# One weight load for the three recurrent matmuls that share a state column block

### What is the reference?

```python
xW = jnp.einsum('ntd,dk->ntk', x, Wx) + b
def step(carry, xw_t):
    prev_h, prev_c = carry
    a = xw_t + prev_h @ Wh                 # (2, 512) @ (512, 2048)
    i, f, o = (jax.nn.sigmoid(a[:, n*Hdim:(n+1)*Hdim]) for n in range(3))
    g = jnp.tanh(a[:, 3*Hdim:])
    next_c = f * prev_c + i * g
    next_h = o * jnp.tanh(next_c)
    return (next_h, next_c), next_h
...
x = x + _L2_cond_ref(x, cond_1024, L2_cond_Wx, L2_cond_Wh, L2_cond_b)
x = x + _L3_cond_ref(x, cond_1024, L3_cond_Wx, L3_cond_Wh, L3_cond_b)
```

### What does the change do?

The loop over the weight parts `k` moves inside the loop over `s`. The three matmuls of one column tile with the same `(h, s)` have the same stationary state columns; the first one (`k == 0`) loads them, the other two are emitted without a weight load. The matmul is built by a new helper.

```diff
+def column_tile(nc, pe, out, stationary, moving, j, start, stop, load):
+    return pe.add_instruction(mybir.InstMatmult(
+        name=nc.get_next_instruction_name(), engine=mybir.EngineType.PE,
+        ins=[pe.lower_ap(moving), pe.lower_ap(stationary)], outs=[pe.lower_ap(out)],
+        start_tensor_calc=start, stop_tensor_calc=stop, tile_size=(P, C), tile_position=(0, C * j),
+        ldweights=None if load else False, bass_skip_group_check=True))
...
                     for h in range(NH):
-                        for k in range(PARTS):
-                            for s in range(NS):
+                        for s in range(NS):
+                            for k in range(PARTS):
                                 for j in range(NJ):
-                                    mm = pe.matmul(gates[l][C * j:C * j + SPAN, 0:NMS * C], placed(state[l], h, s),
-                                                   w[:, h, k, j, s, :],
-                                                   start=(h == 0 and k == 0 and s == 0),
-                                                   stop=(h == NH - 1 and k == PARTS - 1 and s == NS - 1),
-                                                   tile_position=(0, C * j), skip_group_check=True)
+                                    mm = column_tile(nc, pe, gates[l][C * j:C * j + SPAN, 0:NMS * C],
+                                                     placed(state[l], h, s), w[:, h, k, j, s, :], j,
+                                                     start=(h == 0 and k == 0 and s == 0),
+                                                     stop=(h == NH - 1 and k == PARTS - 1 and s == NS - 1),
+                                                     load=(k == 0))
```

### What did one profiled run look like?

The page is one execution under the profiler, slowest core; times in us unless marked ns, Lnnn a source line. Parts: engine busy times, 40 slices in busy tenths (PEclk is TensorE's granted clock), DMA queues, the critical chain, the costliest instruction groups (busy, mean ns, idle before and its releaser), DMA issues.

```text
span 12864.6 us, 944625 instructions
## 1 busy us (share of the span) xinstructions
PE 12406.5 (96%) x430200; PEld 11169.4 (87%) x430200; DVE 7526.6 (59%) x34080; ACT 3045.9 (24%) x20584; POOL 1416.0 (11%) x5241
## 2 busy tenths in 40 slices
PE   7799999999999999999999999999999999999997
PEld 4598898888898888899888888898898888888886
DVE  3265666656666656666656666666665656666664
ACT  0122222222222222222222222222222222222221
POOL 3011111111111111111111111111111111111110
PEclk8999999999999999999999999999999999999999
DMA  3100000000000000000000000000000000000000
GB/s 128 47 7 7 7 7 7 7 7 7 7 7 7 7 7 7 7 7 7 7 7 7 7 7 7 7 8 7 7 7 7 7 7 7 7 7 7 7 7 5
DMA packets 382628, 140.74 MB, mean 11 GB/s; under 512 B 355010, under 2 KB 363202, under 8 KB 378584
## 3 DMA queue, kind: packets, MB, share of 16 engines
q1 hardware_dynamic: 363612, 46.45, 2.3%
q10 hardware_dynamic: 12544, 25.17, 0.5%
q0 software_dynamic: 2432, 8.39, 0.2%
HBM read 63.08 MB, written 16.84 MB: 6 GB/s over the span
## 4 chain that ended last, share of the span: by engine, by line
PE 93%; issue 2%; DVE 1%; ACT 0%; DVEq 0%; POOLq 0%; POOL 0%
PE gates L733 86%; PE proj L753 7%; DVE gates_t L887 0%; DVE pre L892 0%; ACT tanh_c L803 0%; ACT sig L798 0%; DVE prod L899 0%; DVE state L913 0%; DVE state L910 0%; DVE state L906 0%; DVE gc L902 0%; ACT gc L799 0%; DVEq L898 0%; DVEq L886 0%; PE runused L762 0%
## 5 line engine op out<-in xcount | busy, mean ns | idle before, releaser
L733 PE MATMUL gates<-wh,state 128*12 128x256 bf16 x393216 | 11921.3, 273 | 323.9 <-issue 167.3
L733 PEld LDWEIGHTS gates<-wh,state 128*12 128x12 bf16 x393216 | 10237.0, 88 | 1384.9 <-issue 653.9
L887 DVE STREAM_TRANSPOSE gates_t<-gates 128x256 f32<-128x256 f32 x4096 | 1844.5, 450 | 2208.6 <-PE gates L733 2207.1
L798 ACT ACTIVATE sig<-pre 128x16 f32<-128x16 f32 x4096 | 887.8, 217 | 7683.7 <-DVE pre L892 7683.7
L892 DVE TENSOR_REDUCE pre<-gates_t 128x24 f32<-128x96 f32 x4096 | 1332.7, 325 | 140.8
L899 DVE TENSOR_TENSOR prod<-sig,gc 128x16 f32<-128x16 f32 x4096 | 719.6, 176 | 1117.8 <-ACT gc L799 989.7
L906 DVE TENSOR_TENSOR state<-sig,tanh_c 128x8 f32<-128x8 f32 x4096 | 690.0, 168 | 1127.5 <-ACT tanh_c L803 1127.5
L803 ACT ACTIVATE tanh_c<-gc 128x8 f32<-128x8 f32 x4096 | 858.0, 209 | 1702.7 <-DVE gc L902 1702.7
L814 POOL TENSOR_TENSOR x<-x1r,state 128x8 f32<-128x8 f32 x2048 | 435.7, 213 | 5557.9 <-DVE state L913 5557.9
L814 POOL TENSOR_TENSOR y<-x,state 128x8 f32<-128x8 f32 x2048 | 435.7, 213 | 5551.3 <-DVE state L913 5551.3
L753 PE MATMUL proj<-wx,x1p 128*32 128x128 f32 x16384 | 974.8, 274 | 21.5 <-PEq L667 12.1
(11 more groups left out here) (77 smaller groups left out, 1329.1 us busy)
## 6 DMA issues: line engine op xcount, KB each, us to landing
w<-in_w ACTq DMA_DIRECT2D x8, 2048.0 KB, 7.6
out<-y_rows SPq DMA_DIRECT2D x1024, 8.0 KB, 2.4
rows<-in_x SPq DMA_DIRECT2D x16, 512.0 KB, 4.6
x_t_all<-x_t ACTq DMA_DIRECT2D x8, 1024.0 KB, 6.0
x1p<-x_t_all SPq DMA_DIRECT2D x128, 64.0 KB, 3.1
x1r<-x_t_all SPq DMA_DIRECT2D x128, 64.0 KB, 2.6
wx<-in_Wh POOLq DMA_DIRECT2D x8, 512.0 KB, 4.6
wx<-in_Wh POOLq DMA_DIRECT2D x16, 256.0 KB, 5.0
```

What stands on the lines that cost most here:

```text
L733: mm = pe.matmul(gates[l][C * j:C * j + SPAN, 0:NMS * C], placed(state[l], h, s), w[:, h, k, j, s, :], start=(h == 0 and k == 0 and s == 0 ...
L798: act.activation(sig[l][:, 0:2 * HB], pre[l][:, 0:2 * HB], ACT.Sigmoid)
L887: dve.transpose(gates_t[l][:, :, NS * NB:], gates[l][:, 0:NMS * C].rearrange("p (m c) -> p m c", c=C)).then_inc(s["trans"], 1)
```

### How fast was the old version?

| what | value |
|---|---|
| median of three | 12876.11 us |
| profiled execution, its own time | 12866.52 us |
| its span | 12864.6 us |
| mean granted TensorE clock | 0.995 of full speed |
| TensorE matmul busy | 12406.5 us, 96% |
| TensorE weight load busy | 11169.4 us, 87% |
| VectorE busy | 7526.6 us, 59% |
| ScalarE busy | 3045.9 us, 24% |
| chain that ended last | PE 93%, issue 2%, VectorE 1% |
| first recurrent matmul in the chain | 453.26 us |
| one layer alone: last gates matmul to the next step's first | 562.63 to 565.26 us, 2.63 us |

### What happened to the run time?

Change in run time: -4.5%.

| | before | after |
|---|---|---|
| device time, median of 8 | 12875.84 us | 12295.16 us |
| range | 12856.77 to 12885.52 | 12293.21 to 12299.41 |
| ratio | | 0.9551, 95% interval 0.9541 to 0.9562 |
| span of the profiled execution | 12864.6 us | 12294.5 us |
| mean granted clock | 0.995 | 0.994 |

The account below looks back on a forecast made before the run. TensorE was taken to bound the kernel, with some 580 us of interruptions in its matmul stream. From 12,876 us, 320 us for fewer interruptions and 40 us for removed loads gave 12,516 us; predicted 12,510 us, range 12,200 to 12,870.

Parts of the forecast that it names:

- The stream runs dry between the blocks: In the stretch with both layers, TensorE's matmul stream is interrupted because its instructions arrive in blocks; some 580 us.
- 580 us of interruptions: In the window with both layers, 4020 steps at 2.84 us need 11,418 us but took 12,000; the rest is interruptions.
- 55% of the interruptions would go: TensorE instructions per step fall from 208 to 144, so interruptions of the matmul stream shrink by 320 us of 580.
- The loads lie under the matmuls: Recurrent weight loads, 88 ns against 273 ns per matmul, are hidden, so a step's 2.62 us should hardly move.
- 40 us for their removal: Recurrent matmuls of a layer step: removing 64 of 96 weight loads gains 0.01 us a step, 40 us in all.
- The state chain would not become the limit: The other layer's state chain takes 2.63 us of the 3.06 us between two steps of one layer, so it fits.
- A matmul that keeps its weights might start later (13,400 us): Rival: each of 64 matmuls a step without a load starts 2 ns later, 520 us in all; slower: chance 0.12.
- The interruptions might not come from the instruction count (12,870 us): Milder rival: fewer TensorE instructions leave the matmul stream's interruptions, and the time, unchanged; within 0.2%: chance 0.13.

### Why was the prediction right, and one term too small?

The prediction was 12,510 us, faster, with a range of 12,200 to 12,870 us; 12,295.16 us were measured. It forecast a gain of 366 us from 12,876, and 581 us came.

**Main cause.** The kernel before was slowed by the supply of TensorE's instructions. They arrive in blocks of 16384 bytes, 256 instructions; undisturbed, the matmul stream would have used one in 3.50 us, and it got one every 3.66 us on average. So the matmuls stood still 1345 times for more than 0.25 us, 549 us in all, and the gaps over 0.3 us ended 2.28 to 2.87 us behind the start of a fetch. With 64 loads fewer a step asks for a block in 5.05 us, and 6 such gaps are left, 17 us in all, five of them behind a branch, as before the change. That it is the number of instructions in a time, and not the loads, was shown directly: a kernel with the 32 recurrent loads a step of the changed one, whose instruction rate was filled up again with one-column matmuls, while the large ones were cut from 256 to 216 columns to keep the step at 2.85 us, took 13,185.27 us beside 13,174.65 us of the kernel before. The same one-column matmuls with all 256 columns, where a step takes 3.25 us and a block is asked for every 4.00 us, left no gaps but those at the branches. Loading for two of the three parts kept the whole gain, at 12,298.32 us.

**The stream runs dry between the blocks: right.** This was read from gaps that waited for nothing but issue, and from the size of the instruction queue's traffic. The same block size is in the Trainium skill, "Runtime: NRT & Kernel Launch", section "Instruction fetch mechanics", and every packet of TensorE's instruction queue in these traces has 16384 bytes. That section also calls the cost of crossing a block boundary mostly hidden. For the kernels that asked for a block in 4.00 us or more the traces agree; for the kernel before, with 549 us in such gaps, the measurement differs, and it decides.

**580 us of interruptions: right.** That was the window with both layers, 12,000 us, less 4020 steps of 2.84 us. The measured difference of the spans is 570.1 us.

**55% of the interruptions would go: the step that failed.** The prediction scaled them with the instruction count, 31%, and added something for the time that a fixed queue covers. But supply against demand is a threshold: once a block is asked for later than it can be there, nothing is lost. With two loads of three, a step of 176 instructions, 15% fewer than before, all of the gain was there already; 144 added nothing. The sign was at hand ahead of the change: even with the stream held up, 95% of the fetches of the kernel before began at most 4.10 us behind the one before, and 5.05 us asked afterwards is well clear of that. The term measured some 570 us instead of 320. The forecast gave 63% of the gain that came; the measured time lies in its range because the lower end, 12,200 us, left room for all interruptions to go.

**The loads lie under the matmuls: right, and 40 us for their removal was too much.** A step without interruption took 2.62 us for the recurrent matmuls with 96, 64 and 32 loads alike.

**The state chain would not become the limit: right.** Its 2.63 us fit in the 3.06 us between two steps of one layer, which are still 3.06 us; in the stretch with both layers the gates matmuls waited for the state for 0.2 us in all.

**A matmul that keeps its weights might start later (13,400 us): did not happen.** The pace of the matmuls did not change: 96 of them took 2.62 us before and after.

**The interruptions might not come from the instruction count (12,870 us): did not happen.** With all loads put back in the new loop order the time was that of the kernel before (13,159.79 beside 13,159.45 us), so the order gave nothing. That left the loads or the count, and the kernel with few loads and a filled-up count, at 13,185.27 us, decided for the count.

### What carries over to other kernels?

When a stream of short instructions is the limit, look in the same trace where its gaps end. Gaps in the middle of a group, with nothing but issue waited for, that end at a narrow time behind an instruction fetch and mostly follow the long fetches, say that the supply of instructions holds the stream up. The spacing of the fetches against what an undisturbed step asks for then gives the size of the loss; by itself it does not name the cause. Here it paid to take away instructions that lay wholly under others, and it paid nothing beyond the first 32 of a step. A kernel that is bound this way needs the kernel before measured beside it: that one's time moved by 2.2% between two sets of runs, while two kernels below the threshold, one measured in each set, were within 0.03% of each other.

### What did the runs show of the hardware?

- Where a block of 256 instructions was asked for every 3.5 us, TensorE got one every 3.66 to 3.76 us on average, 68 to 70 instructions per us; where it was asked for every 4.00 us or less often, it got it at that pace. The packet itself took only 1.07 to 1.12 us; in the kernel before, the matmuls resumed 1.25 to 1.57 us behind its end, and the next fetch began 1.15 us (median) after they resumed. What the time behind the packet is spent on stays open.
- Gaps stood behind long fetches: in the kernel before, the median packet ahead of a gap over 0.25 us took 1.18 us, and that of the others 0.96 us.
- The kernels bound by supply took 13,159 us in one set of runs and 12,876 us in another, with packets of 1.12 and 1.07 us; the kernel with two loads of three took 12,298 us in the slower set, as the changed one took 12,295 us in the other. What made the packets slower stays open.
- A one-column matmul is not free: four of them, one on each column tile, took some 26 ns of the array, a quarter of the 109 ns of four with 256 columns.
- A matmul without its own load starts no later behind the one before: 96 took 2.62 us with 96, 64 and 32 loads.
- At five branches of TensorE's instruction stream the matmuls stood still for 2.9 to 4.3 us each, in all seven traces; this was 17 us of the time of the kernel after.
